# The front of a fused attention and feed-forward kernel in another order, with filler products on TensorE

### Which function is being tuned?

```python
# x: (8, 512, 256); 16 heads of 64 complex numbers
def attn(x):                       # x is layer-normalised first
    q, k, v = cproj(Wq), cproj(Wk), cproj(Wv)
    phase = cos(t*om) + 1j*sin(t*om)               # per head, om = [omega, -omega]
    qr, kr = q*phase, k*phase
    E = exp(clip(-mu*|i-j|, -30, 0))
    s = Re(qr @ conj(kr).T)
    V = sigma_sq/(2*mu)*(1 - E*E) + eta_sq + gamma_sq
    maha = max(|q|^2 + E*E*|k|^2 - 2*E*s, 0)/V
    logits = -0.5*tau*(nu + 64)*log1p(maha/nu) - 32*log(V)
    out = softmax(causal(logits)) @ v
    return concat(out.real, out.imag) @ Wo
x = x + layernorm(attn(layernorm(x)))
x = x + layernorm(ffn(layernorm(x)))               # silu(gate)*up, 768 wide
```

### Which lines change?

On GpSimd the power that gives the reciprocal deviation of x comes ahead of the whole turns of angle table 0, and the turns, the low parts of weights, the rotations and the products of norms stand in another order. The first tables are loaded with E alone (one of three rows, where two were); the squares of E for the first two pairs are made by ACT from the loaded table (`square_decay`). On DVE the constants (`NCO`) and the third table's vector come ahead of the first pair's rotations, and the copy of the spread constants too; the clipping of angles moves. On TensorE the sum of angles 0 comes behind the turns of x; the fillers go from ten (2, 2, 3, 2, 1) to 25 (3, 6, 5, 1, 3, 3, 1, 3), and projections, scores and values of the first two pairs stand in another order. The diff, cut:

```diff
-V_EXP, V_E, V_LN, V_TABLES, V_NCO = 8, 16, 19, 30, 34
+V_EXP, V_E, V_LN, V_TABLES, V_NCO = 8, 16, 19, 34, 32
...
 # SP
-            first_tables(0, 0, 2)
-            first_tables(1, 0, 2)
+            first_tables(0, 0, 1)
+            first_tables(1, 0, 1)
...
 # GpSimd
-            whole_turns(pool, 0)
             pool.wait_ge(x_ln, 3)
             pool.tensor_tensor(rstd[:, :], rstd[:, :], mhalf[:, :], ALU.pow).then_inc(x_root, 1)
+            whole_turns(pool, 0)
...
-            pool.wait_ge(x_tr, KT)
-            whole_turns(pool, 3)
+            whole_turns(pool, 4)
             pool.wait_ge(x_tr, KT)
             whole_turns(pool, 2)
+            whole_turns(pool, 3)
+            first_low_qk(0)
             whole_turns(pool, 1)
             low_v(0)
-            first_low_qk(0)
             first_low_qk(1)
...
-            pool.wait_ge(first_tab[0][0], 32)
+            pool.wait_ge(e2_act, 1)
             decay_norm(c0, 0, 0, 0)
...
 # TensorE
-            keep_busy(2, py)
-            sum_angles(pe, 0)
+            keep_busy(3, py)
             for j in range(NT):
                 x_turn(j)
-            pe.wait_ge(ang_rdy[0], 3)
-            keep_busy(2, py)
+            sum_angles(pe, 0)
             first_project(0, 0)
             first_project(0, 1)
             first_project(1, 0)
             first_project(1, 1)
+            pe.wait_ge(ang_rdy[0], 3)
+            keep_busy(6, py)
+            spread_constants()
+            sum_angles(pe, 2)
+            first_norm_q()
+            first_norms_k()
             sum_angles(pe, 1)
-            sum_angles(pe, 2)
-            first_norms_k()
-            spread_constants()
-            first_norm_q()
             sum_angles(pe, 4)
+            pe.wait_ge(qb_dve, c0[1] + 1)
+            keep_busy(5, py)
             scores(c0, 0, 0, 0)
             scores(c0, 0, 0, 1)
-            pe.wait_ge(kn_act, c0[2] + 2)
-            project(c1, 1, 0, 0)
-            project(c1, 1, 0, 1)
-            scores(c0, 0, 0, 2)
-            sum_angles(pe, 3)
-            scores(c0, 0, 0, 3)
-            project(c1, 1, 1, 0)
-            project(c1, 1, 1, 1)
             pe.wait_ge(ang_rdy[2], 3)
             pe.wait_ge(ang_rdy[4], 3)
             values(c0, 0, 0)
+            pe.wait_ge(kn_act, c0[2] + 2)
+            project(c1, 1, 0, 0)
+            scores(c0, 0, 0, 2)
+            project(c1, 1, 0, 1)
+            scores(c0, 0, 0, 3)
+            keep_busy(1, py)
             scores(c0, 0, 1, 0)
+            sum_angles(pe, 3)
             scores(c0, 0, 1, 1)
-            pe.wait_ge(qb_dve, c0[1] + 1)
             keep_busy(3, py)
+            project(c1, 1, 1, 0)
             scores(c0, 0, 1, 2)
             pe.wait_ge(ang_rdy[1], 3)
             pe.wait_ge(ang_rdy[3], 3)
             values(c0, 0, 1)
+            keep_busy(3, py)
+            project(c1, 1, 1, 1)
+            scores(c0, 0, 1, 3)
+            keep_busy(1, py)
+            norms_k(c1)
             turn(c0, 0, 0)
-            norms_k(c1)
-            scores(c0, 0, 1, 3)
-            keep_busy(2, py)
+            turn(c0, 0, 1)
             norm_q(c1)
-            turn(c0, 0, 1)
             scores(c1, 1, 0, 0)
             scores(c1, 1, 0, 1)
-            keep_busy(1, py)
+            keep_busy(3, py)
             scores(c1, 1, 0, 2)
...
 # ACT
+            def square_decay(g, hh):
+                act.wait_ge(first_tab[g][0], 32)
+                act.activation(tabs[g][:, 3 * hh + E2_T, :], tabs[g][:, 3 * hh + E_T, :], ACT.Square, scale=-0.5).then_inc(e2_act, 1)
...
-            rope_sine(0)
             x_high(0)
             x_high(1)
-            rope_cosine(0)
...
 # DVE
             for j in range(NT):
                 x_normal(j)
-            angles(dve, 0)
...
+            angles(dve, 0)
+            step(tt(col(NCO + 1), col(SP + 4), col(C1), ALU.mult))
...
+            dve.wait_ge(nco_pe, 1)
+            dve.tensor_copy(nco[:, :, :].rearrange("p h k -> p (h k)"), po[:, 0:3 * H]).then_inc(nco_dve, 1)
             dve.wait_ge(sin_act[0], 3)
             first_rotate(0, RC)
             first_rotate(0, RS)
...
```

More of the change, by code:

```diff
@@ L205, in build @@
         phase_act = [sem(f"phase_act{k}") for k in range(OWN + ROPES - 1)]
+        e2_act = sem("e2_act")
         sin_act = [sem(f"sin_act{k}") for k in range(OWN + ROPES - 1)]
@@ L541, in _ @@
             pool.tensor_tensor(sq[:, 1, 0, :], sq[:, 1, 0, :], sq[:, 1, 1, :], ALU.add).then_inc(sum_pool, 1)
-            whole_turns(pool, 4)
-            pool.wait_ge(ang_rdy[4], 2)
+            pool.wait_ge(sum_pool, c0[2] + 2)
             first_real(0, 1)
@@ L554, in _ @@
             decay_norm(c0, 0, 3, 0)
-            pool.wait_ge(ek_pool, c0[8] + 4)
-            rotated(c1, 1, 0, 1, 0)
+            pool.wait_ge(e2_act, 2)
             decay_norm(c0, 1, 0, 0)
@@ L561, in _ @@
             pool.wait_ge(ek_pool, c0[8] + 6)
+            rotated(c1, 1, 0, 1, 0)
+            sum_squares(c1, 0)
+            decay_norm(c0, 1, 2, 0)
+            decay_norm(c0, 1, 3, 0)
+            pool.wait_ge(ek_pool, c0[8] + 8)
             rotated(c1, 1, 0, 1, 1)
             rotated(c1, 1, 0, 0, 1)
-            sum_squares(c1, 0)
-            decay_norm(c0, 1, 2, 0)
             sum_squares(c1, 1)
@@ L568, in _ @@
             rotated(c1, 1, 1, 0, 0)
-            decay_norm(c0, 1, 3, 0)
-            pool.wait_ge(ek_pool, c0[8] + 8)
             rotated(c1, 1, 1, 0, 1)
-            pool.wait_ge(first_tab[1][0], 32)
+            pool.wait_ge(e2_act, 3)
             decay_norm(c1, 0, 0, 1)
@@ L1114, in _ @@
             c1 = counts(1)
+            phases(act, 2)
             act.wait_ge(p_dve, V_LN)
@@ L1117, in _ @@
             a_step(act.activation(v_lnv, v_v, ACT.Ln))
+            first_high(2)
+            high_qk(1)
             first_square(0, 0)
-            first_high(2)
-            phases(act, 1)
-            high_qk(1)
+            rope_sines(0)
             first_square(0, 1)
@@ L1124, in _ @@
             first_square(1, 1)
-            phases(act, 2)
+            high_v(1)
             phases(act, 4)
+            square_decay(0, 0)
+            phases(act, 1)
             rope_sines(2)
-            rope_sines(1)
             act.wait_ge(nco_dve, 1)
             keep_norm_k(c0, 0, 0)
-            high_qk(2)
+            square_decay(0, 1)
+            square_decay(1, 0)
+            rope_sines(1)
             keep_norm_k(c0, 0, 1)
@@ L1134, in _ @@
             phases(act, 3)
+            log(c0, 0, 0, 0)
             square(c1, 0, 0)
-            high_v(1)
             square(c1, 0, 1)
-            log(c0, 0, 0, 0)
             log(c0, 0, 1, 0)
             log(c0, 0, 2, 0)
+            high_qk(2)
             log(c0, 0, 3, 0)
+            log(c0, 1, 0, 0)
+            rope_sines(3)
             square(c1, 1, 0)
-            rope_sines(3)
             exp(c0, 0, 0)
-            keep_values(c0, 0, 0)
             square(c1, 1, 1)
@@ L1148, in _ @@
             exp(c0, 0, 2)
-            log(c0, 1, 0, 0)
+            exp(c0, 0, 3)
+            keep_values(c0, 0, 0)
+            exp(c0, 1, 0)
             log(c0, 1, 1, 0)
-            keep_turned(c0, 0, 0)
             keep_values(c0, 0, 1)
@@ L1155, in _ @@
             log(c0, 1, 3, 0)
-            exp(c0, 0, 3)
-            exp(c0, 1, 0)
+            square_decay(1, 1)
             exp(c0, 1, 1)
@@ L1160, in _ @@
             keep_norm_k(c1, 1, 1)
+            keep_turned(c0, 0, 0)
             exp(c0, 1, 3)
@@ L1487, in _ @@
             assert done[0] == V_NCO, done
-            angles(dve, 2)
+            settle()
+            dve.wait_ge(p_act, 6)
+            step(stt(v_t3, v_lnv, col(RL), v_t3, ALU.mult, ALU.subtract))
+            settle()
+            step(ts(v_t3, v_t3, col(RB), None, ALU.add))
+            assert done[0] == V_TABLES, done
+            dve.wait_ge(nco_pe, 1)
+            dve.tensor_copy(nco[:, :, :].rearrange("p h k -> p (h k)"), po[:, 0:3 * H]).then_inc(nco_dve, 1)
+            dve.wait_ge(sin_act[0], 3)
+            first_rotate(0, RC)
+            first_rotate(0, RS)
+            first_rotate(0, IS)
+            first_rotate(0, IC)
+            angles(dve, 2)
+            first_rotate(1, RC)
+            first_rotate(1, RS)
+            first_rotate(1, IS)
+            first_rotate(1, IC)
+            dve.wait_ge(nco_dve, 1)
+            bounds(c0, 0, 0, py)
             first_imaginary(1, 0)
             angles(dve, 1)
[L1491 to L1495, removed]
+            first_imaginary(0, 0)
             angles(dve, 4)
@@ L1499, in _ @@
             decay(c0, 0, 0, 0)
-            low_qk(2, 0)
             distance(c0, 0, 0, 0)
             decay(c0, 0, 1, 0)
+            first_imaginary(0, 1)
             distance(c0, 0, 1, 0)
+            decay(c0, 0, 2, 0)
+            distance(c0, 0, 2, 0)
+            decay(c0, 0, 3, 0)
             dve.wait_ge(sin_act[1], 3)
             rotate(c1, 1, 0, RC)
-            decay(c0, 0, 2, 0)
             rotate(c1, 1, 0, IS)
-            distance(c0, 0, 2, 0)
```

(28 more changed lines are left out.)

### What does the profiler show before the change?

The page is one execution under the profiler, slowest core; times in us unless marked ns, Lnnn a source line. Parts: engine busy times, 40 slices in busy tenths (PEclk is TensorE's granted clock), DMA queues, the critical chain, the costliest instruction groups (busy, mean ns, idle before and its releaser), DMA issues.

```text
span 300.2 us, 4902 instructions; the slowest of 8 cores (279.5 to 300.2 us)
## 1 busy us (share of the span) xinstructions
PE 280.6 (93%) x1446; PEld 218.0 (73%) x1446; DVE 235.1 (78%) x549; ACT 212.3 (71%) x444; POOL 201.6 (67%) x200
## 2 busy tenths in 40 slices
PE   2997999999999999999999999999999999998990
PEld 1462667556897789688968896888789779866980
DVE  3699496985896988798879887989999897386445
ACT  4793696986868766866686678668968979716641
POOL 4779359675896867687769876887899770012461
PEclk9999688888888888888888888889999999999996
DMA  6349969419851575059006990650080010000002
GB/s 155 126 59 126 219 48 75 125 69 275 234 180 49 109 241 183 30 112 302 10 1 144 254 338 1 144 173 0 9 236 4 0 36 3 0 2 1 0 2 71
DMA packets 13499, 31.13 MB, mean 104 GB/s; under 512 B 1072, under 2 KB 2336, under 8 KB 13472
## 3 DMA queue, kind: packets, MB, share of 16 engines
q1 hardware_dynamic: 12816, 28.44, 39.0%
q0 software_dynamic: 464, 2.36, 2.4%
q10 hardware_dynamic: 192, 0.01, 0.0%
HBM read 27.01 MB, written 3.79 MB: 103 GB/s over the span
## 4 chain that ended last, share of the span: by engine, by line
PE 66%; DMA 12%; DVE 7%; SPq 4%; ACT 4%; issue 3%; POOL 2%; POOLq 0%; DVEq 0%; ACTq 0%
PE pa L683 11%; PE py L749 11%; PE ps L726 10%; PE po L761 9%; PE pp L714 6%; DMA rope_d<-xn 5%; PE pp L738 5%; DMA vec_d<-vec 5%; PE pa L694 2%; SPq L389 2%; PE pa L702 2%; DMA w_raw<-wqkv 1%; PE pa L899 1%; PE ps L899 1%; PE py L786 1%
## 5 line engine op out<-in xcount | busy, mean ns | idle before, releaser
L502 POOL TENSOR_TENSOR qk<-rm 64x512 f32<-64x512 f32 x56 | 77.7, 1387 | 11.5 <-DVE rm L1314 8.1
L511 POOL TENSOR_TENSOR ek<-tabs,kn 128x512 f32<-128x512 f32 (+1 forms) x64 | 56.4, 887 | 30.8 <-DVE lg L1409 15.0
L1415 DVE CUSTOM_DVE_ANT_0 lg<-lg,tabs,nco 128x512 f32<-128x512 f32 (+1 forms) x64 | 54.2, 867 | 1.7 <-DMA tabs<-vec_d 1.5
L683 PE MATMUL pa<-xt,wt 128*128 128x512 f32 x168 | 53.8, 462 | 0.0
L726 PE MATMUL ps<-qk 128*128 128x512 f32 (+3 forms) x128 | 51.9, 495 | 0.7 <-DVE lg L1409 0.6
L749 PEld LDWEIGHTS py<-pt,vt 128*128 128x128 f32 x280 | 42.3, 212 | 5.6 <-ACT pt L1106 1.9
L749 PE MATMUL py<-pt,vt 128*128 128x128 f32 x280 | 45.0, 297 | 1.0 <-ACT pt L1106 1.0
L683 PEld LDWEIGHTS pa<-xt,wt 128*128 128x128 f32 x168 | 34.9, 213 | 10.3 <-issue 4.2
L1400 DVE TENSOR_TENSOR ps<-ps,tabs 128x512 f32<-128x512 f32 (+1 forms) x64 | 31.5, 494 | 10.7 <-PE ps L726 9.9
L1106 ACT ACTIVATE pt<-pp 128x512 f32<-128x512 f32 (+3 forms) x57 | 24.9, 437 | 18.8 <-PE pp L738 18.4
L1314 DVE TENSOR_TENSOR rm<-pa,tabs 128x512 f32<-128x512 f32 x56 | 36.5, 679 | 0.9 <-ACT sq L1076 0.7
(11 more groups left out here) (227 smaller groups left out, 453.9 us busy)
## 6 DMA issues: line engine op xcount, KB each, us to landing
tabs<-vec_d SPq DMA_DIRECT2D x6, 1536.0 KB, 12.3
w_raw<-wqkv SPq DMA_DIRECT2D x7, 768.0 KB, 12.9
tabs<-rope_d SPq DMA_DIRECT2D x6, 512.0 KB, 7.3
tabs<-vec_d SPq DMA_DIRECT2D x4, 512.0 KB, 12.6
wot<-wo SPq DMA_DIRECT2D x8, 256.0 KB, 5.9
rope_d<-rope_w SPq DMA_DIRECT2D x7, 256.0 KB
tabs<-vec_d SPq DMA_DIRECT2D x4, 256.0 KB, 12.1
w_raw<-wqkv SPq DMA_DIRECT2D x3, 256.0 KB, 5.8
```

Of the source, the lines that this page charges most:

```text
L502: pool.tensor_tensor(qk[part * DH:(part + 1) * DH, g % 2, z * HH + hh, :], rm[row, 2 * part, :], rm[row, 2 * part + 1, :], ALU.add if part ...
L511: pool.tensor_tensor(ek[:, n % 2, 0:w], tab(par, hh, E2_T, w), kn[:, hh, 0:w], ALU.mult).then_inc(ek_pool, 1)
L683: last = mm(pa[r][:, :], wproj(g, z, kt, a, r * P, (r + 1) * P), xt[:, kt, b, :], start=(n == 0), stop=(n == 3 * KT - 1))
L1415: dve.tensor_tensor_reduce(lg[:, hh, at(n)], lg[:, hh, at(n)], tab(g % 2, hh, T3_T, w), head_nco(g, hh, 0), 3e38, ALU.add, ALU.min, nmax[: ...
```

### How fast was the old version?

| what | value |
|---|---|
| time, median of 3 runs | 300.68 us (300.37 to 301.45) |
| the profiled execution's own time | 302.08 us |
| its span, slowest core (core 6) | 300.2 us |
| spans of cores 0 to 7 | 297.4, 299.0, 279.5, 283.7, 279.7, 282.6, 300.2, 297.7 us |
| granted TensorE clock of cores 0 to 7 | 0.881, 0.887, 0.985, 0.983, 0.982, 0.984, 0.879, 0.879 |
| busy PE, DVE, ACT, POOL | 280.6, 235.1, 212.3, 201.6 us |

### What was predicted before the run?

It took TensorE on the slowest core to bound the front: about 8.7 us freed against 15 us of added fillers, net about 6 us later, of which 3 to 4 us were counted, giving 304.0 us (298.0 to 308.0).

### What happened to the run time?

Run time went down by 2.3%.

| what | before | after |
|---|---|---|
| time, median | 300.52 us (300.25 to 301.45, 4 runs) | 293.84 us (293.54 to 294.10, 4 runs) |
| ratio, with its 95% interval | | 0.9772 [0.9748, 0.9796] |
| the profiled execution's own time | 302.08 us | 293.54 us |
| span of its slowest core | 300.2 us | 291.7 us |
| slowest core whose clock never stood at 0.81 | 283.7 us | 291.7 us |

What follows compares the result with a forecast made beforehand.

Steps and rivals of the forecast that it cites:

- TensorE ends the front, and every added product must fit into time that the change frees on it: TensorE on the slowest core, busy almost without a break from 14 us; the change frees about 8.7 us there.
- The projections start 1.6 us earlier: Front: x's power no longer behind two GpSimd roundings, two fillers gone; projections, at 16.54 us before, start 1.6 us earlier.
- The drop of the clock to 0.50 in the front goes: Front on TensorE: three pairs of angle products, the norms and the first scores give back some 5 us.
- Eleven fillers ahead of the first score make 9.5 us, five more behind it 5.5 us, and TensorE reaches the second pair about 6 us later: Front on TensorE: added fillers cost 15 us; net about 6 us later at the second pair, 3 to 4 counted.
- DVE's rotations wait for the constants' spread, behind six fillers: Front on DVE: the rotations now also wait for the constants' spread, behind six fillers; no size given.
- The loop behind, with TensorE full, has no room to win the delay back: Loop behind the front: with TensorE full, no delay is won back, save a wait or two of 1 us.
- The other way, 296.5 us, if the fillers fall wholly into waits: Front: fillers fill TensorE's waits for DVE, earlier start and kept clock come through, about 296.5 us; faster by over 0.5%: 0.27.

### Why was the prediction wrong?

The prediction was 304.0 us (298.0 to 308.0), slower; measured were 293.84 us, faster by 2.3%. The main cause of the measured outcome is a level of the granted TensorE clock, 0.81, that held four cores of the profiled kernel before from about 43 to 202 us and is on no core of the kernel after. It made the part behind the front 232.35 us on the slowest core; at full clock it is 214.9 us, 17.45 us less. Against that the front became 8.95 us longer. The sum is the 8.5 us between the two profiled spans; the medians are 6.7 us apart, as the profiled execution before was 1.6 us over its median.

Point by point, each step of the prediction first:

- *TensorE ends the front, and every added product must fit into time that the change frees on it.* Right in part. With the 22 fillers behind the turns of x taken out of the changed kernel it took 283.68 us, 10.2 us less. Had they all stood in waits, taking them out would have given nothing; but they make some 18.9 us of products (an estimate, 22 times 0.86 us), so their net cost is about half of their time.
- *The projections start 1.6 us earlier.* They started 3.1 us earlier (13.45 against 16.54 us); the term was too small by half.
- *The drop of the clock to 0.50 in the front goes.* The fall between 30 and 38 us did go. But the second pair's two projections of k, which started at 46.38 us, now stand apart, and the last starts at 58.98 us, right ahead of the sums of squares of that k. On all eight cores TensorE waited 3.4 us there for DVE's rotations, and five of the eight fell to 0.50 again between 62 and 76 us. From the last score tile ahead of the wait to the end of the front the three cores that did not fall took 12.02 us, the slowest core 16.03 us: the second fall cost it 4.0 us. The forecast had neither the wait nor this fall.
- *Eleven fillers ahead of the first score make 9.5 us, five more behind it 5.5 us, and TensorE reaches the second pair about 6 us later.* The two sets ahead of the first score take 5.31 and 4.45 us, 9.76 us together. The second pair's third score came 8.95 us later than on the slowest core before, and 9.8 to 12.6 us later than on the four cores that kept their clock. So the net delay was set too small: the wait of 3.4 us and the 4.0 us of the second fall are in it and were not forecast.
- *DVE's rotations wait for the constants' spread, behind six fillers.* Right: DVE is busy 0.06 of 4 us between 20 and 24 us on the slowest core, and waits 4.78 us for the spread.
- *The loop behind, with TensorE full, has no room to win the delay back.* This is the step that failed. It took the loop's length as given, at the clock that it had on the slowest cores before. The four cores that ran the same loop at full clock, and ended 16.5 us sooner at their slowest (283.7 against 300.2 us), stood in the same view and were not made a rival.
- *The other way, 296.5 us, if the fillers fall wholly into waits.* It comes within 2.7 us of the measured time, but by luck: its condition did not hold, as the fillers cost 10.2 us, and it does not have the level in it. Its own two terms, the start 1.6 us earlier and the 5 us of the kept clock, would have made 294 us and not 296.5.

What of the change keeps the level away? On the chip where the kernel before took 300 us, either part did: the new order without the added fillers took 283.68 us, the old order with eleven fillers ahead of the first score 287.09 us, with six of them 284.68 us, with the other five 287.03 us. With the order alone the level still came in one execution of four, with the six in one of five. The six took away the fall to 0.50, the five left it on seven cores of eight and thinned the dense work right behind it; the kernel before had both. But the two together do not bring the level in by themselves: cores 2 to 5 of the kernel before had both and stayed at 1.00, and five cores of the kernel after came out of their second fall straight into the loop and stayed at 1.00. What brings the level in stays open, and so does whether any small change of the front would keep it away on that chip. The control for that, the five fillers put ahead of the first projections, ran only on other chips, where the kernel before itself took 293.70 and 289.60 us: on the one it took 295.46 us, on the other 287.18 to 293.76 us in three executions and 695.42 us in a fourth. On the first of them it took the fall to 0.50 away on three cores, and these came to 0.81 later all the same (one of them for the 10 us from 100 us on).

The Trainium skill, "TensorE: Matmul & The Clock Gate", section "Seeing it yourself", states that a peak-current limiter takes a die to 13/16 of the clock once three of its cores run dense products, and holds it while the load lasts. The figure agrees with the 0.81 of the traces. The condition does not: all eight cores of the kernel after run the loop at 1.00 (core 7 with TensorE busy 19.55 of 20 us), and of the kernel before two, four, six or eight cores fell, in pairs. In single executions of variants the four cores 0 to 3 fell together, as in one of the new order without fillers, at means of 0.81 to 0.82.

On the third chip, where the kernel before took 289.60 us, the five fillers alone gave no gain: 289.38 us by the medians, and a ratio of 1.0147 [1.0061, 1.0233]. The whole change was not timed there; that its longer front would make it slower on such a chip is an inference from the front's 8.95 us.

### What carries over to other kernels?

Before pricing a change, put the cores beside each other: cores that do the same work at another granted clock give the price of that clock at once, here 16.5 us of 300, more than the 15 us at which the forecast priced all of its fillers. A filler product is free only where the engine would have waited; here the fillers' net cost was about half of their time: take fillers out again, one set at a time, once the order has changed (10.2 us). When an order is changed, look at what an engine will ask for next: a projection moved to right ahead of its use brought a wait of 3.4 us, at which the clock fell again on five cores of eight. And a gain that comes from a clock level belongs to the chip on which it was measured until another chip has shown it.

### What did the runs show of the hardware?

The granted clock has a level of 0.81, beside full speed (2.4 GHz) and 0.50 (1.2 GHz), which in the trace of the kernel before came in at 42 to 44 us on pairs of cores and went at about 202 us on all four at once, with the loop unchanged on either side. The time of the same kernel differs from chip to chip: 300, 293.7 and 289.6 us on three. The level was held for 160 us in the trace of the kernel before, and in the variants traced it came in spells of some 10 us on the second chip and of some 4 us on the third. On the first chip small changes in the first 40 us kept it away in most executions. At one and the same wait of 3.4 us the clock fell to 0.50 on five cores and stayed at 1.00 on three.
